# Two layer norms' sums over the feature axis: GpSimd adds the chunks, TensorE gathers the total

### What does this kernel compute?

```python
# x: (16, 2048, 1024) fp32; D = 1024 features, H = 4096 hidden
n = layernorm(x)                                      # first norm, over D
r = sigmoid(n @ W_r.T); i = sigmoid(n @ W_i.T)
a = exp(8 * r * log_sigmoid(lambd))
x = x + scan_t(h = a*h + sqrt(max(1 - a*a, 0)) * i*n) # linear recurrence in time
m = layernorm(x)                                      # second norm, over D
g = gelu(m @ absmean(W_fc).T)                         # ternary weights
x = x + layernorm(g, ln_w, ln_b) @ absmean(W_proj).T  # third norm, over H
```

### What was edited?

For tiles 2 to 7 (k >= 2) stx copies and stat_pair are gone from the first and second norm. ScalarE writes fp32 squares into two buffers by turns. GpSimd adds the eight chunks of x and the eight squares, one chunk of each in turn, seven adds each, into two fp32 tiles. ScalarE rounds both sums to bf16, VectorE subtracts the rounded part from the sum and writes the remainder as bf16, and TensorE adds both parts up over the partitions with four 128 x 128 matmuls of ones (gather) in place of the spread. The gather of the first norm stands at the place of the spread, behind W_fc group 9; that of the second norm stands behind eight matmuls of W_proj chunk 5, where the spread stood behind chunk 4. Tiles 0 and 1 keep the old way.

```diff
+def n_add(k, c):
+
+    return 7 * (k - 2) + max(c, 1)
...
+    sum_x = [None, ch(t_a, 0), rs_t[:, :]]
+    sum_s = [None, ch(t_a, 1), mb_t[:, :]]
+    sq_at = [None, [ch(t_q, 0), ch(t_q, 1)], [stx[:, :].bitcast(F32), stq[:, :].bitcast(F32)]]
...
+        def sums(k, which):
+
+            src = xb[k % 2]
+            for c in range(1, ND):
+                if which == 1:
+                    if c == 1:
+                        E.wait_ge(v_x1, k * ND)
+                        x_landed(E, k, 0)
+                    x_landed(E, k, c)
+                else:
+                    if c == 1:
+                        E.wait_ge(v_ln1, n_ln1(k, 7))
+                    E.wait_ge(v_x1, k * ND + c + 1)
+                if c > 1:
+                    E.wait_ge(g_x[which], n_add(k, c - 1))
+                E.tensor_tensor(sum_x[which], ch(src, 0) if c == 1 else sum_x[which], ch(src, c), ALU.add
+                                ).then_inc(g_x[which], 1)
+                E.wait_ge(a_s[which], (k - 2) * ND + c + 1)
+                if c > 1:
+                    E.wait_ge(g_s[which], n_add(k, c - 1))
+                E.tensor_tensor(sum_s[which], sq_at[which][0] if c == 1 else sum_s[which], sq_at[which][c % 2], ALU.add
+                                ).then_inc(g_s[which], 1)
+
+        for k in range(2, NSUP):
+            sums(k, 1)
+            sums(k, 2)
...
-                    if first == 0 and direct(k):
+                    if first == 0:
...
+        def gather(k, which, bS, bQ):
+
+            for b, src, n in ((bS, stx, 1), (bQ, stq, 2)):
+                E.wait_ge(a_hi[which], 2 * (k - 2) + n)
+                E.matmul(b[:, :], ones_bf[:, :], ch(src, 0), start=True, stop=False)
+                E.wait_ge(v_lo[which], 2 * (k - 2) + n)
+                m = E.matmul(b[:, :], ones_bf[:, :], ch(src, 1), start=False, stop=True)
+            m.then_inc(p_bc[which], 1)
...
-                if k + 1 < NSUP:
+                if k == 0:
                     if n in (2, 4, 6, 8):
                         if n == 2:
-                            if k == 0:
-                                E.wait_ge(v_inv, 1)
-                            else:
-                                E.wait_ge(v_ev0, k * ND - 1)
-                        stat_pair(k + 1, 0, n - 2, pY[0])
+                            E.wait_ge(v_inv, 1)
+                        stat_pair(1, 0, n - 2, pY[0])
                     if n == 9:
-                        E.wait_ge(a_so[1], k + 1)
-                        if k:
-                            E.wait_ge(v_ev0, k * ND)
+                        E.wait_ge(a_so[1], 1)
                         spread(1, rs_t, pY[0], pY[1])
+                elif k + 1 < NSUP and n == 9:
+                    E.wait_ge(v_ev0, k * ND)
+                    gather(k + 1, 1, pY[0], pY[1])
...
-            stat_pair(k, 1, 4, pS)
-            y_part(k - 1, 4, 0, 26)
-            stat_pair(k, 1, 6, pS)
-            y_part(k - 1, 4, 26, NH)
-            E.wait_ge(a_so[2], k)
-            if k == 1:
+                stat_pair(k, 1, 4, pS)
+                y_part(k - 1, 4, 0, 26)
+                stat_pair(k, 1, 6, pS)
+                y_part(k - 1, 4, 26, NH)
+                E.wait_ge(a_so[2], k)
                 E.wait_ge(v_cwo, 3)
-            spread(2, rs_t, pS, pQ)
-            for d in (5, 6, 7):
+                spread(2, rs_t, pS, pQ)
+                y_part(k - 1, 5, 0, NH)
+            else:
+                y_part(k - 1, 4, 0, NH)
+                y_part(k - 1, 5, 0, 8)
+                E.wait_ge(a_mb[3], k)
+                E.wait_ge(v_var[3], k)
+                gather(k, 2, pS, pQ)
+                y_part(k - 1, 5, 8, NH)
+            for d in (6, 7):
...
-            if copy:
-                E.activation(ch(stx, sl), ch(xb[k % 2], c), AF.Copy)
             E.activation(ch(stq, sl), ch(xb[k % 2], c), AF.Square).then_inc(a_sq, 1)
+
+        def square(k, which, c):
+
+            if which == 1:
+                if c == 0:
+                    E.wait_ge(v_x1, k * ND)
+                x_landed(E, k, c)
+            else:
+                E.wait_ge(v_x1, k * ND + c + 1)
+                if c == 0:
+                    E.wait_ge(p_bc[1], k)
+            if c >= 2:
+                E.wait_ge(g_s[which], n_add(k, c - 2))
+            E.activation(sq_at[which][c % 2], ch(xb[k % 2], c), AF.Square).then_inc(a_s[which], 1)
+
+        def rounded_sums(k, which):
+
+            E.wait_ge(g_x[which], n_add(k, 7))
+            if which == 2:
+                E.wait_ge(g_s[2], n_add(k, 6))
+            else:
+                E.wait_ge(p_bc[2], k - 1)
+            E.activation(ch(stx, 0), sum_x[which], AF.Copy).then_inc(a_hi[which], 1)
+            E.wait_ge(g_s[which], n_add(k, 7))
+            E.activation(ch(stq, 0), sum_s[which], AF.Copy).then_inc(a_hi[which], 1)
...
+            if k and k + 1 < NSUP:
+                for c in range(3):
+                    square(k + 1, 1, c)
...
-                    if 0 <= n < ND:
-                        prep(k + 1, 0, n, k + 1 > 1)
+                    if k == 0 and 0 <= n < ND:
+                        prep(1, 0, n)
+                    if k and n < 5:
+                        square(k + 1, 1, n + 3)
                     if n == 8:
-                        E.wait_ge(p_st, n_st(k + 1, 0, 6))
-                        E.wait_ge(v_ln2, n_ln2(k, 7))
-                        sums_out(1, pY[0], rs_t)
+                        if k == 0:
+                            E.wait_ge(p_st, n_st(1, 0, 6))
+                            E.wait_ge(v_ln2, n_ln2(k, 7))
+                            sums_out(1, pY[0], rs_t)
+                        else:
+                            rounded_sums(k + 1, 1)
                     if n == 10:
                         E.wait_ge(p_bc[1], k + 1)
+                        E.wait_ge(v_ln2, n_ln2(k, 7))
...
+        def remainder(k, which, n):
+
+            E.wait_ge(a_hi[which], 2 * (k - 2) + n + 1)
+            full, at = ((sum_x, stx), (sum_s, stq))[n]
+            E.tensor_tensor(ch(at, 1), full[which], ch(at, 0), ALU.subtract).then_inc(v_lo[which], 1)
...
+                if k and k + 1 < NSUP and h == 9:
+                    remainder(k + 1, 1, 0)
+                    remainder(k + 1, 1, 1)
...
             evac(k - 1, 3)
+            if k > 1:
+                remainder(k, 2, 0)
+                remainder(k, 2, 1)
             E.wait_ge(p_bc[2], k)
```

More of the change, by code:

```diff
@@ L119, in n_st @@
 def n_st(k, which, c):
-    return 8 * which + c + 1 if k == 0 else 16 + (k - 1) * 8 + which * 4 + c // 2 + 1
+    return 8 * which + c + 1 if k == 0 else 16 + which * 4 + c // 2 + 1
 def n_prep(k, which, c):
     return (2 * k + which) * 8 + c + 1
+def n_add(k, c):
+    return 7 * (k - 2) + max(c, 1)
 def n_ln1(k, c):
@@ L228, in build_nc @@
     a_step, a_clam, a_sq = sem("a_step"), sem("a_clam"), sem("a_sq")
+    a_s = [None, sem("a_s1"), sem("a_s2")]
+    a_hi = [None, sem("a_hi1"), sem("a_hi2")]
     a_so = [None, sem("a_so1"), sem("a_so2"), sem("a_so3")]
@@ L240, in build_nc @@
     v_ln1, v_ln2 = sem("v_ln1"), sem("v_ln2")
+    v_lo = [None, sem("v_lo1"), sem("v_lo2")]
     v_q, v_qm, v_scan, v_x1 = sem("v_q"), sem("v_qm"), sem("v_scan"), sem("v_x1")
@@ L244, in build_nc @@
                                              sem("v_cwo"), sem("v_cw"))
+    g_x = [None, sem("g_x1"), sem("g_x2")]
+    g_s = [None, sem("g_s1"), sem("g_s2")]
+    sum_x = [None, ch(t_a, 0), rs_t[:, :]]
+    sum_s = [None, ch(t_a, 1), mb_t[:, :]]
+    sq_at = [None, [ch(t_q, 0), ch(t_q, 1)], [stx[:, :].bitcast(F32), stq[:, :].bitcast(F32)]]
     def x_landed(E, k, c):
@@ L265, in build_nc @@
     CW_AT = {3: (0, 1), 5: (1, 4)}
-    direct = lambda k: k < 2
     of_s = lambda k: 32.0 if k < 2 else 1.0
@@ L520, in tensor @@
                         cw_mm(*CW_AT[e])
-                if e in (4, 6):
+                if k == 1 and e in (4, 6):
                     if e == 4:
@@ L557, in stepped, with prep @@
             E.wait_ge(a_step, steps)
-        def prep(k, which, c, copy):
+        def prep(k, which, c):
             sl = c % 2
@@ L619, in l3, with gate_step @@
             E.activation(ch(t_q, e % 2), ch(t_q, e % 2), AF.Ln, bias=1.0).then_inc(a_l3, 1)
-        def gate_step(k, e, mid, copy):
+        def gate_step(k, e, mid):
             first = act_1(k, e)
@@ L627, in gate_step, with second_sums, gate_tail @@
             if e >= 2:
-                prep(k, 1, e - 2, copy)
+                second_sums(k, e - 2)
             l3(k, e)
-        def gate_tail(k, copy):
+        def second_sums(k, c):
+            if k < 2:
+                prep(k, 1, c)
+            else:
+                square(k, 2, c)
+        def gate_tail(k):
             e5(k, 7)
-            prep(k, 1, 6, copy)
-            prep(k, 1, 7, copy)
+            second_sums(k, 6)
+            second_sums(k, 7)
         absn = 0
@@ L731, in scalar @@
         for c in range(ND):
-            prep(0, 0, c, False)
+            prep(0, 0, c)
         E.wait_ge(a_clam, 1)
@@ L741, in scalar @@
```

(15 more changed lines are left out.)

### Where does the old version spend its time?

One profiled execution on the slowest core, in us unless ns is written; L12 is line 12 of the kernel. 1 busy time (PEld: TensorE's weight loads), 2 busy tenths in 40 slices (PEclk: granted clock), 3 DMA queues, 4 the chain that ended last, 5 costly groups with the idle time before them and its releaser, 6 DMA issues.

```text
span 1344.5 us, 19642 instructions; the slowest of 8 cores (1341.1 to 1344.5 us)
## 1 busy us (share of the span) xinstructions
PE 1242.6 (92%) x6260; PEld 525.7 (39%) x6260; DVE 841.7 (63%) x1508; ACT 753.9 (56%) x1162; POOL 23.3 (2%) x44
## 2 busy tenths in 40 slices
PE   2755778899999999999999999999999999999998
PEld 0212233344444434444444434444444434444443
DVE  4688777766557836676557835675557835675333
ACT  3678888844467273864467264854467264851310
POOL 2000002100000000000000000000000000000000
PEclk8977998989999999999999999999999999999999
DMA  9964866521000200011000200021000200000001
GB/s 189 287 213 117 250 198 198 171 73 62 1 1 24 79 25 1 9 61 58 1 1 24 79 25 1 9 63 56 1 0 25 85 18 1 9 32 24 1 25 40
DMA packets 32789, 85.20 MB, mean 63 GB/s; under 512 B 4016, under 2 KB 4016, under 8 KB 32688
## 3 DMA queue, kind: packets, MB, share of 16 engines
q1 hardware_dynamic: 26928, 67.16, 15.9%
q0 software_dynamic: 5760, 16.78, 5.1%
HBM read 71.34 MB, written 16.78 MB: 66 GB/s over the span
## 4 chain that ended last, share of the span: by engine, by line
PE 73%; ACT 11%; issue 7%; DVE 6%; DMA 3%; ACTq 0%; DVEq 0%; SPq 0%; POOL 0%; POOLq 0%
PE yp L464 30%; PE gp L374 24%; PE gp L358 13%; PE pS L412 2%; ACT qi L657 1%; DMA wp_f<-wp 1%; PE pS L400 1%; ACT stq L571 1%; ACT g_f L706 1%; ACT gp L595 1%; ACT gp L604 1%; ACT stx L570 1%; DVE t_q L864 1%; DMA ln<-wp 1%; ACT t_a L609 1%
## 5 line engine op out<-in xcount | busy, mean ns | idle before, releaser
L374 PE MATMUL gp<-ln,wfc_f 128*128 128x512 bf16 x2048 | 459.1, 381 | 3.3 <-DVE wfc_f L938 3.3
L464 PE MATMUL yp<-g_f,wp_f 128*128 128x512 bf16 x2048 | 455.4, 380 | 0.7 <-DVE tmp L909 0.7
L706 ACT ACTIVATE g_f<-gp 128x512 bf16<-128x512 f32 x256 | 151.9, 596 | 346.0 <-PE gp L374 339.7
L374 PEld LDWEIGHTS gp<-ln,wfc_f 128*128 128x128 fp8e4 x2048 | 194.5, 98 | 262.9 <-issue 41.1
L464 PEld LDWEIGHTS yp<-g_f,wp_f 128*128 128x128 fp8e4 x2048 | 198.2, 98 | 253.3 <-issue 19.1
L899 DVE TENSOR_TENSOR gsq_f<-g_f 128x512 bf16<-128x512 bf16 x256 | 108.7, 425 | 232.6 <-ACT g_f L706 229.7
L358 PE MATMUL gp<-ln,wr_q 128*128 128x512 bf16 x512 | 125.7, 388 | 17.8 <-DVE ln L845 6.4
L358 PE MATMUL gp<-ln,wi_q 128*128 128x512 bf16 x512 | 123.0, 384 | 5.0 <-DVE t_q L869 5.0
L904 DVE TENSOR_SCALAR g_f<-g_f,lnw_pp 128x512 bf16<-128x512 bf16 x256 | 87.0, 348 | 18.1 <-PE pS L412 18.0
L595 ACT ACTIVATE gp<-gp 128x1024 f32<-128x1024 f32 x64 | 64.5, 1007 | 46.3 <-PE gp L358 46.3
L845 DVE TENSOR_TENSOR ln<-tmp,mb_t 128x512 bf16<-128x512 f32 x114 | 78.6, 689 | 6.8
(11 more groups left out here) (153 smaller groups left out, 988.8 us busy)
## 6 DMA issues: line engine op xcount, KB each, us to landing
wp_f<-wp SPq DMA_DIRECT2D x32, 512.0 KB, 7.3
y<-xb SPq DMA_DIRECT2D x64, 256.0 KB, 2.1
xb<-x SPq DMA_DIRECT2D x48, 256.0 KB, 3.3
ln<-wp POOLq DMA_DIRECT2D x10, 512.0 KB, 5.3
wp_f<-wp POOLq DMA_DIRECT2D x9, 512.0 KB, 5.7
xb<-x SPq DMA_DIRECT2D x8, 512.0 KB, 7.7
wfc_f<-wfc SPq DMA_DIRECT2D x8, 512.0 KB, 19.4
g_f<-wfc SPq DMA_DIRECT2D x8, 512.0 KB, 18.7
```

Source lines behind the costliest of these rows:

```text
L374: m = E.matmul(bank(b), wfc_q[:, h * D + d * 128:h * D + (d + 1) * 128], ch(ln[k % 2], d), start=(d == 0), stop=(d == ND - 1))
L464: m = E.matmul(pY[b][:, :], wp_q[:, (d * NH + kh) * 128:(d * NH + kh + 1) * 128], ch(g_sb, kh), start=(kh == 0), stop=(kh == NH - 1))
L706: E.activation(ch(g_sb, h), bank(h % 4), AF.Gelu).then_inc(a_gelu, 1)
```

### How long did it take before?

| | before |
|---|---|
| median of three runs | 1348.03 us |
| profiled execution, its own time | 1346.05 us |
| its span, slowest core | 1344.5 us |
| PE busy | 1242.6 us (92%) |
| DVE busy | 841.7 us (63%) |
| ACT busy | 753.9 us (56%) |
| POOL busy | 23.3 us (2%) |
| PE in the chain that ended last | 73% |
| PE, L387 on stx or stq (stat_pair) | 208 matmuls, 0.38 to 0.40 us each, four at a time |
| 704 to 853 us (one tile): PE, DVE, ACT busy | 148.51, 93.18, 83.53 of 149 us |

### What happened to the run time?

Slower: a run takes 2.6% more time than it did.

The change is slower: 1385.05 us (median) against 1347.74 us, a ratio of 1.0265 with a 95% interval of 1.0249 to 1.0282, 37 us more. (The 1348.03 us told ahead are the median of three executions, 1347.74 that of four.) In some executions of either kernel the cores of one die are granted a lower clock and the time is longer (one of four of the changed kernel: 1548.32 us); ratios, and times told with "about", leave these out.

The account below looks back on a forecast made before the run. TensorE was taken to set the pace; 5.5 us lost against 4.6 won per tile, over six tiles, gave plus 5 us: 1353 us, range 1330 to 1364.

Parts of the forecast that it names:

- the price of this holding for TensorE: Second norm's normalizations: four next-tile adds cost 4 to 5.5 us if the engines hold each other up; 2.8 us come through.
- Slack of 2.0 us behind the normalizations: Behind the second norm's gather: VectorE's norm ends before the next matmul stream needs its last chunk, leaving 2.0 us.
- The gather of the second norm waits about 2 us: After the last gate chunk, two adds, a rounding and a subtraction precede the gather: about 2 us of TensorE waiting.
- The first norm's gather waits 0.7 us: At the first norm's gather, TensorE waits perhaps 0.7 us for the rounded sums.
- TensorE saves 2.3 us per norm, 4.6 us per tile, if nothing waits: Each norm drops four pairs and a spread, 3.2 us, and adds four matmuls, 0.87 us; 28 us for 12 norms.
- An add between 0.69 and 1.38 us: A GpSimd add, priced by no row, was bounded by one and two VectorE adds, 0.69 to 1.38 us.
- The way to the other side: GpSimd's adds do not delay VectorE, normalizations end in their slack, only short gather waits remain: 1332 us; faster had 0.37.

### Why was the prediction right on the side and wrong on the size?

The prediction was 1353 us, within 1330 to 1364, with 0.50 for slower; measured are 1385. The side was right, the loss seven times as large, and outside the range.

The main cause of the measured outcome is that VectorE operations with two inputs in SBUF are held while a GpSimd add runs. A normalization goes from 0.69 us to 1.56 to 1.75 us. With the adds replaced by memsets of nearly the same length, which read nothing, the kernel took 1328.3 us instead of 1385.0; with adds that nobody uses put into the kernel before, that kernel took 1385.0 instead of about 1348. Evictions that start within an add, with one input in PSUM and one in SBUF, kept their 0.68 us. Whether the reading of an add or its computing does the holding was not separated by a run of its own.

The Trainium skill, SBUF — State Buffer, section Who interferes with whom, states that a VectorE instruction with two SBUF inputs contends with a GpSimd instruction that reads SBUF, not with one that only writes it; its section Summary: rules for kernel authors states that the second of the two to issue blocks fully until the first finishes. The traces agree: 1.56 to 1.75 us beside adds, 0.69 us beside memsets, and a normalization that started within an add ended 0.55 us after it.

The step that failed is the price of this holding for TensorE. The prediction named the holding as likely, but charged it in one place only: four adds among the second norm's normalizations cost VectorE 4 to 5.5 us, of which slack takes 2.0, so 2.8 us per tile reach TensorE. It was 4.1 us there, 1.7 us more by the clock behind that wait, and 1.4 us at an earlier eviction; the last two the prediction had put at nothing.

Point by point:

- Slack of 2.0 us behind the normalizations. The stretch itself was forecast well: the adds cost VectorE 3.9 us (10.9 instead of 7.0 us for five chunks). But the slack was measured at the start of the W_fc stage, and an earlier wait binds: the eviction of W_proj chunk 5 (VectorE's reading of its finished accumulator) comes behind those five chunks in VectorE's queue, and chunk 7, which adds up in the same accumulator, may start only behind it. There no slack is left: in tile 7, among whose normalizations no adds fall, chunk 7 already waits 0.25 us; with adds it waited 4.13 us in the tile that was read most closely. The start of W_fc, which the prediction watched, then waited for nothing.
- The clock was left out of the sum. Behind that wait the granted clock was 0.80, and 32 matmuls took 8.75 us instead of 7.07, 1.7 us more.
- The second norm's own adds, among the gates, were not charged either. They hold the gates' operations and the evictions there: 1.43 us of waiting ahead of W_proj chunk 4, for the eviction of chunk 2. With the second norm alone summed by GpSimd the kernel took about 1354 us.
- The gather of the second norm waits about 2 us, because two adds, a rounding and a subtraction stand before it: the number came out, by luck. Its matmuls took 2.99 us from the first to the next stream where 0.87 would do, 2.1 us more. But with memsets in place of the adds the same steps took 2.9 us instead of 5.4, TensorE came to the gather 4.3 us behind the last gate chunk where 2.8 were forecast (747.7 less 744.93), and the gather waited for nothing. So that wait is the holding again.
- The first norm's gather waits 0.7 us: it did not wait; the third norm's first statistics waited 0.5 us in the same stage, for a square of W_fc's output that an add had held.
- TensorE saves 2.3 us per norm, 4.6 us per tile, if nothing waits: somewhat too high. With memsets in place of the adds the same tile took 147.5 us instead of 150.7 (third norm's spread at 682.71 and 830.23), 3.2 us less, with 0.6 us of eviction waits left in it (0.32 at chunk 4, 0.25 at chunk 7): a saving of 3.8 us. Over the whole kernel that variant was 20.0 us faster than 1348.3 (1328.34 / 0.9852), not 28.
- An add between 0.69 and 1.38 us: right for one that is not disturbed (1.27 us); beside VectorE it took up to 1.72 us.
- The way to the other side, with VectorE not delayed, was put at 1332 us. By the prediction's own terms (4.6 won less 2.7 waited, six times) it would be 1337; the kernel with memsets took 1328.3, since neither gather waited.

The ledger of the tile read most closely, in us: 1.4 at chunk 4, 2.1 in the gather, 4.1 at chunk 7, 1.7 by the clock, 0.5 in W_fc, together 9.8. Less the 3.8 saved that is 6.0 of the 6.1 us by which the tile grew. Against the kernel with memsets, which has 0.6 of these waits itself, 9.2 are left, and its tile is 9.3 us shorter (147.5 against 156.8).

The kernel with memsets was 56.7 us faster than the change (1385.05 less 1328.34); how these divide between the two norms is known only roughly. With the first norm alone summed by GpSimd the kernel took 1364.2 us, with the second alone about 1354. If half of the 20.0 us that the kernel with memsets won belongs to each norm, holding costs 26 us by the first norm's adds and 16 us by the second's, and 15 us come only when both are there.

### What carries over to other kernels?

Before work is given to GpSimd, list what VectorE does in the same stretch: each operation with two inputs in SBUF that started within an add grew by 0.6 to 1.1 us here, and 28 adds per tile without any user cost 37 us. A chain of dependent steps can be long for the same reason: priced alone it was 2.9 us, held it was 5.4. Then look for the first consumer in VectorE's queue order behind the stretched operations, not for the stage that is named after them: it was the eviction that frees an accumulator, and not the normalized data. And put a price on the matmuls behind a wait as well: 32 of them took 1.7 us more here.

### What did the runs show of the hardware that was not expected?

An operation of VectorE with one input in PSUM is not held. In the kernel after, the eviction L1013 reads yp in PSUM and r_t in SBUF:

```profile
759.75 0.68 DVE L1013 TENSOR_TENSOR tmp<-yp,r_t 128x512 f32<-128x512 f32 x1
```

and GpSimd's add was running before it started and after it ended:

```profile
759.44 1.27 POOL L375 TENSOR_TENSOR rs_t<-rs_t,xb 128x512 f32<-128x512 f32 x1 [0.76 <-DVE xb L987]
```

It took 0.68 us, as it does with GpSimd idle, and the add its undisturbed 1.27. In the profiled core 18 of these evictions start well within an add, and all take 0.68 us; all twelve normalizations of L944 that do, with both inputs in SBUF, take 1.75 or 1.76 us instead of 0.68. The same page of the Trainium skill, section Who interferes with whom, states that an instruction with at most one SBUF input, outside the two-port modes, does not contend; the rows agree.

The bf16 scaling of W_fc's output, which has a single tile as input, was held nevertheless:

```profile
808.70 1.35 DVE L1008 TENSOR_SCALAR g_f<-g_f,lnw_pp 128x512 bf16<-128x512 bf16 x1
...
812.98 0.34 DVE L1008 TENSOR_SCALAR g_f<-g_f,lnw_pp 128x512 bf16<-128x512 bf16 x1
```

1.35 us (L1008) beside an add, 0.34 us behind the last one. The same section of the Trainium skill states that such operations can enter a two-port mode and then contend; the rows agree that they are held, but do not show the mode.

A memset of 128 x 512 fp32 on GpSimd took 0.52 us.
